# A graph kernel on one core: three of eight wide one-hots and three of eight scaled rows move to GpSimd

## The edit

GpSimd makes the wide one-hot of tiles 1, 3 and 6 of every eight; DVE still makes those tiles' narrow ones, and the wide ones of the other five. ScalarE's share of the histogram is as it was. In the scaling of x ScalarE does rows 0 to 4 of each chunk and GpSimd rows 5 to 7, in place; the store waits for both. The second sorted gather counts on the first one's semaphores, which makes room for the new ones.

```diff
@@ -39,6 +39,8 @@
 SLOTS = 6
 HOTS = 8
 HOTS_ACT = (0, 2, 4, 5, 7)
+HOTS_POOL = (1, 3, 6)
+Y_ACT = 5
 DEEP = 4
 
 RING = 64
@@ -332,10 +335,10 @@
             over(sp, chunks, SLOTS_Y, (0, load_y))
 
 
-            def land(got, ready):
+            def land(got, ready, before):
 
                 def part(q, r):
-                    sp.wait_ge(got[q], r * 16 + 16)
+                    sp.wait_ge(got[q], r * 16 + 16 + before)
                     sp.sem_inc(ready, 1)
                 return part
 
@@ -349,7 +352,7 @@
                 return part
 
             sp.wait_ge(t_table, TABLES)
-            over(sp, tiles, LANDING, (0, land(m_got, m_ready)), (-FREE_LAG, give_back(0, m_step, m_free)))
+            over(sp, tiles, LANDING, (0, land(m_got, m_ready, 0)), (-FREE_LAG, give_back(0, m_step, m_free)))
 
 
             for k in range(ACC_BANKS):
@@ -389,7 +392,7 @@
             for k in range(SLOTS):
                 sp.dma_start(xin[k][:, :, :], node_rows(x1_dram, k)).then_inc(f_x[k], 16)
             sp.wait_ge(t_table, 4 + TABLES)
-            over(sp, tiles, LANDING, (0, land(n_got, n_ready)), (-FREE_LAG, give_back(1, n_step, n_free)))
+            over(sp, tiles, LANDING, (0, land(m_got, n_ready, tiles // LANDING * 16)), (-FREE_LAG, give_back(1, n_step, n_free)))
 
 
             for k in range(ACC_BANKS):
@@ -444,6 +447,32 @@
                         bass.IndirectOffsetOnAxis(lists[v][:, i:i + 1], 0),
                         bounds_check=None, oob_is_err=True).then_inc(got[i % LANDING], 16)
 
+            pool.wait_ge(s_place, 1)
+
+            def hot_pool(k, i):
+                t = i * HOTS + HOTS_POOL[k]
+                since(pool, s_counted, t - HOTS + 1)
+                nc.gpsimd.tensor_scalar(hot_c[HOTS_POOL[k]][:, :], iota_h[:, 0:cols], place[:, 1, t:t + 1], None,
+                                        ALU.is_equal).then_inc(s_hot_pool, 1)
+
+            for n in range(tiles // HOTS * len(HOTS_POOL)):
+                hot_pool(n % len(HOTS_POOL), n // len(HOTS_POOL))
+
+
+            pool.wait_ge(s_dinv, 1)
+
+            def scale_y_pool(k, i):
+                c = i * SLOTS_Y + k
+                pool.wait_ge(y_ld[k], i * 16 + 16)
+                for r in range(Y_ACT, ROWS):
+                    last = nc.gpsimd.tensor_scalar(y_slot[k][:, r, :], y_slot[k][:, r, :],
+                                                   dinv[:, c * ROWS + r:c * ROWS + r + 1], None, ALU.mult)
+                last.then_inc(y_done_pool, 1)
+
+            for c in range(chunks):
+                scale_y_pool(c % SLOTS_Y, c // SLOTS_Y)
+
+
             pool.wait_ge(t_table, LISTS)
             for k in range(SLOTS_Y):
                 pool.wait_ge(y_st[k], 16 * len(range(k, chunks, SLOTS_Y)))
@@ -466,7 +495,7 @@
             pool.wait_ge(t_table, 4 + LISTS)
             for h in range(2):
                 pool.wait_ge(e_st[h], 16 * (groups // 2))
-            gather_sorted(1, msg_dram, rings[1], n_free, n_ready, n_got)
+            gather_sorted(1, msg_dram, rings[1], n_free, n_ready, m_got)
 
 
             def add_f(k, i):
@@ -494,6 +523,8 @@
                 pe.wait_ge(s_hot, t + 1)
                 if k in HOTS_ACT:
                     pe.wait_ge(s_hot_act, i * len(HOTS_ACT) + HOTS_ACT.index(k) + 1)
+                else:
+                    pe.wait_ge(s_hot_pool, i * len(HOTS_POOL) + HOTS_POOL.index(k) + 1)
                 nc.tensor.matmul(count_ps, hot_p[k][:, :], hot_c[k][:, :], start=isinstance(t, int) and t == 0,
                                  stop=isinstance(t, int) and t == tiles - 1).then_inc(s_counted, 1)
 
@@ -672,7 +703,7 @@
             def scale_y(k, i):
                 c = i * SLOTS_Y + k
                 act.wait_ge(y_ld[k], i * 16 + 16)
-                for r in range(ROWS):
+                for r in range(Y_ACT):
                     last = nc.scalar.activation(y_slot[k][:, r, :], y_slot[k][:, r, :], ACT.Copy,
                                                 scale=dinv[:, bass.ds(c * ROWS + r, 1)])
                 last.then_inc(y_done, 1)
@@ -680,6 +711,7 @@
             def store_y(k, i):
                 c = i * SLOTS_Y + k
                 act.wait_ge(y_done, c + 1)
+                act.wait_ge(y_done_pool, c + 1)
                 act.dma_start(node_rows(y_dram, c), y_slot[k][0:held(c), :, :]).then_inc(y_st[k], 16)
 
             over(act, chunks, SLOTS_Y, (0, scale_y), (-1, store_y))
@@ -885,11 +917,13 @@
                 t, k = i * 2 * HOTS + k, k % HOTS
                 if k % 4 == 0:
                     since(dve, s_counted, t - HOTS + 4)
-                if k not in HOTS_ACT:
-                    nc.vector.tensor_scalar(hot_p[k][:, :], iota_h[:, 0:P], place[:, 0, bass.ds(t, 1)], None,
-                                            ALU.is_equal)
-                nc.vector.tensor_scalar(hot_c[k][:, :], iota_h[:, 0:cols], place[:, 1, bass.ds(t, 1)], None,
-                                        ALU.is_equal).then_inc(s_hot, 1)
+                if k in HOTS_POOL:
+                    hot = nc.vector.tensor_scalar(hot_p[k][:, :], iota_h[:, 0:P], place[:, 0, bass.ds(t, 1)], None,
+                                                  ALU.is_equal)
+                else:
+                    hot = nc.vector.tensor_scalar(hot_c[k][:, :], iota_h[:, 0:cols], place[:, 1, bass.ds(t, 1)], None,
+                                                  ALU.is_equal)
+                hot.then_inc(s_hot, 1)
 
             over(dve, tiles, 2 * HOTS, (0, one_hot))
 
```

More of the change, by code:

```diff
@@ L221, in program @@
         s_dve, s_place = sem("s_dve"), sem("s_place")
-        s_away, s_hot_act = sem("s_away"), sem("s_hot_act")
+        s_away, s_hot_act, s_hot_pool = sem("s_away"), sem("s_hot_act"), sem("s_hot_pool")
         s_hot, s_counted, s_root, s_dinv = sem("s_hot"), sem("s_counted"), sem("s_root"), sem("s_dinv")
-        y_ld, y_st, y_done = sems("y_ld", SLOTS_Y), sems("y_st", SLOTS_Y), sem("y_done")
+        y_ld, y_st, y_done, y_done_pool = (sems("y_ld", SLOTS_Y), sems("y_st", SLOTS_Y), sem("y_done"),
+                                           sem("y_done_pool"))
         t_summed, t_table = sem("t_summed"), sem("t_table")
@@ L233, in program @@
         m_st = sems("m_st", ACC_BANKS)
-        n_got, n_ready, n_free, n_hot, n_step, n_bank, n_out = (
-            sems("n_got", LANDING), sem("n_ready"), sem("n_free"), sem("n_hot"), sem("n_step"), sem("n_bank"),
+        n_ready, n_free, n_hot, n_step, n_bank, n_out = (
+            sem("n_ready"), sem("n_free"), sem("n_hot"), sem("n_step"), sem("n_bank"),
             sem("n_out"))
```

## The computation

```python
# x: 50000 x 128, src and dst: 50000 edges (dst sorted), edge_attr: 50000 x 128, all f32
def _L0_gnn_ref(x, edge_index, W, b):
    n = x.shape[0]
    loop = jnp.arange(n, dtype=edge_index.dtype)
    src = jnp.concatenate([edge_index[0], loop])
    dst = jnp.concatenate([edge_index[1], loop])
    xw = x @ W
    deg = jax.ops.segment_sum(ones, dst, num_segments=n)
    dinv = jnp.where(deg > 0, jax.lax.rsqrt(deg), 0.0)
    msg = xw[src] * (dinv[src] * dinv[dst])[:, None]
    return jax.nn.relu(jax.ops.segment_sum(msg, dst, num_segments=n) + b)

def _L1_gnn_ref(x, edge_index, edge_attr, W, b, gamma, beta):
    row, col = (edge_index[0], edge_index[1])
    h = jnp.concatenate([x[row], x[col], edge_attr], axis=-1) @ W + b
    msg = jax.nn.relu(_layernorm(h) * gamma + beta)
    return jax.ops.segment_sum(msg, row, num_segments=x.shape[0])

x = _layernorm(x + _L0_gnn_ref(x, edge_index, W0, b0))
x = _layernorm(x + _L1_gnn_ref(x, edge_index, edge_attr_128, W1, b1, gamma, beta))
```

## Where the time went without the edit

| what | value |
|---|---|
| time, median of 3 runs | 2940.89 us |
| profiled execution | 2942.24 us, span 2940.4 us |
| mean granted TensorE clock | 0.767 of full speed |
| busy: PE, DVE, ACT, POOL | 1650.6, 1651.8, 1095.6, 1615.3 us |
| histogram: first wide one-hot starts, last `hot_p` ends | 13.38 us, 133.98 us |
| ScalarE's table load and square root of the counts, DVE's reciprocal | 133.99 to 138.4 us |
| 13 to 160 us: busy DVE, ACT, POOL | 142.71, 143.80, 0.00 us |
| 160 to 310 us: busy DVE, ACT, POOL | 130.32, 98.08, 15.79 us |
| first sorted gather starts | 282.65 us |

### One profiled run, no edit

The page is one execution under the profiler, slowest core; times in us unless marked ns, Lnnn a source line. Parts: engine busy times, 40 slices in busy tenths (PEclk is TensorE's granted clock), DMA queues, the critical chain, the costliest instruction groups (busy, mean ns, idle before and its releaser), DMA issues. The chain is left out here.

```text
span 2940.4 us, 46572 instructions
## 1 busy us (share of the span) xinstructions
PE 1650.6 (56%) x9716; PEld 1418.4 (48%) x9717; DVE 1651.8 (56%) x6890; ACT 1095.6 (37%) x3001; POOL 1615.3 (55%) x1634
## 2 busy tenths in 40 slices
PE   7700445655579996666666666666645555551000
PEld 2200345555568885555555555655545555551000
DVE  9998556784567775334334434334343333336996
ACT  8995012345467774222222222222222222222332
POOL 0001677777500001777777777777757777775442
PEclk9955666688899998788787878788878777775555
DMA  1095123334357673333333333333333333336884
GB/s 68 20 404 223 51 73 86 101 118 131 104 212 255 242 251 132 96 106 106 103 109 103 103 109 103 103 109 103 105 120 105 100 109 103 105 103 230 312 305 182
DMA packets 202096, 411.86 MB, mean 140 GB/s; under 512 B 37737, under 2 KB 89309, under 8 KB 202029
## 3 DMA queue, kind: packets, MB, share of 16 engines
q1 hardware_dynamic: 88456, 154.43, 15.5%
q0 software_dynamic: 50176, 102.86, 13.7%
q10 hardware_dynamic: 63396, 153.90, 13.5%
HBM read 257.17 MB, written 153.87 MB: 140 GB/s over the span
## 5 line engine op out<-in xcount | busy, mean ns | idle before, releaser
L567 PE MATMUL acc<-dense,got_a 128*128 x3136 | 559.7, 353 | 427.2 <-SPq L339 307.5
L567 PEld LDWEIGHTS acc<-dense,got_a 128*128 128x128 f32 x3136 | 519.7, 260 | 467.8 <-issue 467.5
L461 POOL DMA_INDIRECT got_a<-x_dram,src_safe x392 | 369.8, 943 | 494.0 <-DMA x_dram<-dense 374.9
L442 POOL DMA_INDIRECT dense<-y_dram,list_y x392 | 383.0, 977 | 403.4 <-DVE list_y L1009 277.3
L442 POOL DMA_INDIRECT dense<-msg_dram,list_m x392 | 372.3, 950 | 139.3 <-issue 115.2
L461 POOL DMA_INDIRECT got_b<-x_dram,dst_safe x392 | 370.9, 946 | 119.5 <-issue 119.5
L1076 DVE TENSOR_SCALAR got_a<-iota_h,key_rel 128x128 f32<-128x128 f16 x784 | 177.5, 312 | 316.1 <-PE acc L567 315.6
L1076 DVE TENSOR_SCALAR got_a<-iota_h,dense 128x128 f32<-128x128 f16 x784 | 174.2, 306 | 179.7 <-PE acc L567 178.5
L705 ACT ACTIVATE dense<-acc,dinv 128x128 f32<-128x128 f32 x392 | 111.7, 368 | 384.5 <-PE acc L567 374.5
L1202 DVE BATCH_NORM_STATS2 stats<-bank 128x6 f32<-128x128 f32 x196 | 43.6, 284 | 299.8 <-PE bank L635 299.8
L1202 DVE BATCH_NORM_STATS2 stats<-acc 128x6 f32<-128x128 f32 x196 | 43.6, 284 | 295.3 <-PE acc L635 295.3
(11 more groups left out here) (186 smaller groups left out, 3452.8 us busy)
## 6 DMA issues: line engine op xcount, KB each, us to landing
dense<-in_x SPq DMA_DIRECT2D x96, 512.0 KB, 7.1
agg<-dense ACTq DMA_DIRECT2D x98, 256.0 KB, 2.1
msg_dram<-msg ACTq DMA_DIRECT2D x98, 256.0 KB, 2.4
osum<-dense ACTq DMA_DIRECT2D x98, 256.0 KB, 2.2
ea<-in_edge_attr SPq DMA_DIRECT2D x97, 256.0 KB
y_dram<-dense ACTq DMA_DIRECT2D x48, 512.0 KB, 8.7
dense<-agg SPq DMA_DIRECT2D x48, 512.0 KB, 5.2
x_dram<-dense ACTq DMA_DIRECT2D x48, 512.0 KB, 4.5
```

The lines of the kernel that those rows point to most:

```text
L442: nc.gpsimd.indirect_dma_start(ring[:, i % RING * D:(i % RING + 1) * D], None, table, bass.IndirectOffsetOnAxis(lists[v][:, i:i + 1], 0), ...
L461: nc.gpsimd.indirect_dma_start(got[g][k][:, :], None, x1_dram, bass.IndirectOffsetOnAxis(safe[side][:, t:t + 1], 0), bounds_check=None, oo ...
L567: nc.tensor.matmul(acc_flat[:, bass.ds(to[k], D)], hots[k][:, :], rings[v][:, bass.ds(of[k], D)], start=False, stop=True, skip_group_check ...
```

## Expected

The prediction took ScalarE and DVE together to set the histogram's pace, with the sort on DVE also on the path. It summed 2941 + 37 + 18 = 2996 us, range 2942 to 3050.

## Measured

Change in run time: +2.3%.

With the change the kernel takes 3008.91 us, the median of 4 runs (3004.32 to 3010.18), against 2941.07 us before: a ratio of 1.0229 (95% interval 1.0211 to 1.0246), 68 us slower. The profiled execution spans 3002.5 us, against 2940.4 us.

The account below looks back on a forecast made before the run.

Parts of the forecast that it names:

- the histogram's term: Histogram: 49 rounds grow from 2.46 to 3.2 us, 0.75 us each, so it takes 37 us longer.
- DVE's relief gives nothing, as ScalarE sets the same pace: Histogram: ScalarE's five pairs keep the round at 2.46 us, so taking three wide one-hots from DVE saves nothing.
- The rival in which ScalarE's pace hid a wait: Histogram: ScalarE waits for counts held up by DVE; rounds fall to 2.0 us, saving 22 us, 2918 us; faster 0.08.
- A wide one-hot on GpSimd at an estimated 0.5 us, with 0.90 us as the bound: Histogram: 392 columns with one input take GpSimd 0.5 us, 1.5 us a round; two-input bound 0.90 us.
- Alone that fits: Histogram: GpSimd's three wide one-hots, 1.5 us a round, fit into the 2.46 us round if nothing contends.
- GpSimd and DVE exclude each other, 1.73 + 1.5 = 3.2 us a round: Histogram: DVE's 1.73 us and GpSimd's 1.5 us run one after the other at SBUF, adding 37 us in all.
- The scaling of x is off the path: Scaling of x: ScalarE ends at 268 us, the first sorted gather starts at 282.65; savings only widen 14 us of slack.
- GpSimd's multiplies slow the sort by 18 us: Sort: 147 GpSimd multiplies of 0.25 us each, about half held against DVE's two-input exchanges, add 18 us.
- The sum: Whole kernel: 37 us from the histogram and 18 us from the sort delay all later stages, giving 2996 us.

## Looking back

### Why the prediction was right, and where its steps missed

The main cause: three comparisons of 392 columns take GpSimd 3 x 1.25 us one after the other, and that is longer than the 2.46 us in which DVE and ScalarE had made all of eight tiles' one-hots. The histogram's round went to 3.74 us, and 49 rounds cost 62.7 us. With the one-hots alone on GpSimd the kernel took 3005.02 us against 2941.69 us, 63 of the 68 us. The direction and the stage were foreseen; the mechanism of the histogram's term was not, so it is in part luck that the total came near.

- **DVE's relief gives nothing, as ScalarE sets the same pace: right in effect.** ScalarE's five pairs, 0.49 us apart, took the whole round of 2.46 us and weren't touched. But DVE wasn't a second pacemaker. "0.0 us of idle time" was read as that, and it hid short waits under instructions still running: DVE's eight wide and three narrow one-hots needed 2.34 us by the distances between their starts. The rival in which ScalarE's pace hid a wait, and rounds might fall to TensorE's 2.0 us, didn't come true either: ScalarE's pairs kept those 0.49 us also where it had just been held and had room to catch up.
- **A wide one-hot on GpSimd at an estimated 0.5 us, with 0.90 us as the bound: wrong, and this is the step that failed.** It takes 1.25 us. The bound came from an addition of 128x1024 f32, 2345 ns or 2.29 ns an element, by plain division; the single-input comparison costs 2.5 ns a column and 0.27 us besides, in f16 and f32 alike. I took one input to be cheaper than two, and it wasn't. "Alone that fits" was wrong too: 3.75 us don't fit into 2.46 us.
- **GpSimd and DVE exclude each other, 1.73 + 1.5 = 3.2 us a round: wrong as a mechanism.** GpSimd took 1.24 us alone and a median of 1.257 us beside DVE, so DVE didn't stretch it here. With whole instructions excluded, the round would have been 1.64 + 3.75 = 5.4 us. What does happen is that each instruction of GpSimd holds some of DVE's up, by 0.51 us in all. In the change that isn't what binds: 1.64 + 3 x 0.51 = 3.2 us is below GpSimd's 3.75, and that it equals the forecast 3.2 us is chance. It does bind where GpSimd has time to spare: with one wide one-hot of eight on GpSimd the histogram was 7.9 us longer (kernel 2951.68 us), with two 21.5 us (2967.58 us). That GpSimd contends with DVE instructions in a two-port mode, or with two SBUF inputs, is in the Trainium skill, "GPSIMD Engine Reference", Key points. The traces agree in that DVE's f16 comparisons lose those 0.51 us; in which mode they run no trace shows. The Trainium skill, "SBUF — State Buffer", in "SBUF: two separate sides", has the loser blocked for the whole instruction; the traces differ, with DVE's longest wide one-hot in the changed kernel at 684 ns beside GpSimd instructions of 1250 ns, and others at their old 0.24 and 0.31 us. Only two DVE instructions lasted about that long, the first to meet GpSimd when its one-hots went to scratch and DVE made all of its own.
- **The scaling of x is off the path: right.** With the scaling alone on GpSimd, ScalarE was busy 41 us less and idle 41 us more, waiting for the loads of x and for GpSimd. Its last row started at 267.3 us, against 267.5 before, and the list by which y is gathered came 20 us behind it.
- **GpSimd's multiplies slow the sort by 18 us: the way was right, the size threefold too large.** The sort took 6.4 us longer (149.5 us against 143.1), and the kernel with the scaling alone was 5.5 us slower. The multiply takes 0.58 us alone, not 0.25 us, and 0.836 us on average beside the sort: there GpSimd does much of the waiting.
- **The sum.** 37 + 18 = 55 us was forecast and 68 us measured. The histogram was 26 us too small and the sort 12 us too large; two misses of opposite sign made the total nearer than its larger term.

### What to carry to other kernels

Before work is moved to an idle engine, ask whether the engine that is relieved sets the pace alone: here ScalarE needed the whole 2.46 us, so a perfect move could give nothing. Zero idle time doesn't settle that where instructions overlap; the distances between starts do, and they gave DVE 2.34 us. Then compare the moved work, at that engine's own length and in sequence, with the round, and take that length from an instruction of the same form and width: scaling down a wide one leaves out the fixed part. GpSimd's elementwise work isn't free even when nobody waits for it, since each comparison of 392 columns here cost DVE about 0.5 us of its time.

### What the runs showed of the hardware

- GpSimd's tensor_scalar took 1250 ns for 392 columns and 590 ns for 128, f16 or f32, compare or (580 ns) multiply; a constant in place of the scalar per lane saved 5% (1186 ns).
- With GpSimd busy without pause, the medians of DVE's f16 instructions rose by the same 0.28 us with 128 and with 392 columns, while some kept their length. Each GpSimd comparison cost DVE 0.51, 0.51 and 0.50 us with one, two and three of them in a round. Who gives way isn't fixed: packed back to back, GpSimd kept its length (median 1257 ns); one at a time among DVE's instructions it took 1506 ns on average; and beside the sort's two-input exchanges its multiply took 836 ns, against 580 ns alone.
- TensorE's granted clock was 1.00 of full speed over the histogram before and averaged 0.68 over the slower one after, part of it at 1.2 GHz in place of 2.4. It was still 1.00 from 13.4 to 60 us, with TensorE busy for 37.34 of 46.60 us, and 0.55 from 60 to 130 us. It isn't the cause: GpSimd had no idle time there, so no count was late for it. The longer mean of a count matmul (491 ns against 335) isn't the clock's either: it was 492 ns already in that first stretch, and 513 ns at a clock of 1.00 where GpSimd's one-hots went to scratch. The windows (length, busy us and counts of PE, PEld, DVE, ACT, POOL, then granted clock, DMA share, GB/s), before and after:

```profile
13.40:138.40 125.00, 103.26 (x392) 36.58 (x392) 121.86 (x541) 122.25 (x492) 0.00 (x0) 1.00 0.08 31
```

```profile
13.40:202.00 188.60, 149.50 (x392) 40.29 (x392) 157.65 (x395) 138.76 (x495) 184.28 (x148) 0.68 0.05 21
```
